# GpSimd's order of work in an attention round, with the round's order of matmuls remade

## What was changed

GpSimd's round goes shift, edge, context ends, widening, mixing, where it went edge, shift, context ends, mixing, widening. The strings of `ORDER` are new: both keep 64 M in a round, with 13 of them in the last three steps, and the four PSUM banks for maxima stay as they were. R stands in steps 3 and 6 (before: 0 and 6), P in step 12 (before: 8), F in step 14 (before: 10), D in step 3 (before: 2), B in step 6 (before: 5). Steps 0 to 6 hold 31 M (before: 36), steps 7 to 12 hold 20 (before: 15). `WSTEPS` is not changed.

```diff
 ORDER = (
-    "MRMMMNMMMMNMXMV", "NMMMMCN", "SMDMSMMSS", "MSVSSXSMM",
-    "MVSMSMMSVMSM", "SSMBSSMM", "SMSMVSMRMXMSM", "VSSSMVSMMM",
-    "MSSSPS", "MSSVSSMMM", "SVSSMSF", "SMXMSMMSS",
-    "VSMSSVS", "SMMMSVTMSS", "MKMSVMSSMMSVMM", "SSSMVSM",
+    "NMVNMCMMM", "NMMMN", "MMMSSSMMS", "MRDMSMSSMVMS",
+    "SMMSVSMMSMM", "SSSSMXMM", "SBRSMVSMMMS", "SVSSMMSM",
+    "VXMMMSSSVS", "SMMSVSS", "MMSMVSMSS", "MVMSMSMSVSX",
+    "MMSMSPXSMS", "SVSMSMMSV", "TSMVSSSKMMMFMM", "MSSSVSMMM",
 )
...
             def iteration(g, qb):
                 it = g * QB + qb
+                cut_shift(it)
                 if qb in EDGES:
                     zero_edge(it, qb)
-                cut_shift(it)
                 if it:
                     add_ends(it - 1)
-                mix_band(g, it, qb)
                 if it < LAST:
                     for k in range(RUNITS):
                         widen_rel(it + 1, k)
+                mix_band(g, it, qb)
```

## What the kernel has to compute

```python
b, s, d = x.shape                       # 2, 2048, 256; 16 heads of 16; R = 64
dist = jnp.clip(idx[None, :] - idx[:, None], -R, R) + R
pe_k, pe_v = rel_emb_k[dist], rel_emb_v[dist]
q = q / jnp.sqrt(hd)
score = jnp.einsum('bhqd,bhkd->bhqk', q, k) + jnp.einsum('bhqd,qkd->bhqk', q, pe_k)
attn = jax.nn.softmax(score, axis=-1)
ctx = jnp.einsum('bhqk,bhkd->bhqd', attn, v) + jnp.einsum('bhqk,qkd->bhqd', attn, pe_v)
```

## Where the time went without the edit

| what | value |
| --- | --- |
| time, median of 3 runs | 2295.47 us (2281.3 to 2311.24) |
| profiled execution: its time, its span | 2289.69 us, 2288.0 us |
| busy: PE, VectorE (DVE), ScalarE (ACT), GpSimd (POOL) | 2075.3, 1895.7, 1311.1, 672.9 us |
| stretch 1000 to 1850 us: busy DVE, PE, ACT | 728.42, 786.06, 569.11 of 850 us |
| DVE maxima L1195, 2048 of them | 1277.2 us busy |
| POOL mix: L848 x64, L854 x32 | mean 4575 and 4562 ns |
| POOL widening L829 x128 | mean 653 ns |
| DVE weights L1302, L1305, L1308, longest | 508, 1181, 281 ns |
| DVE weights L1314, L1320, L1326, median and longest | 466 and 3168, 306 and 3076, 466 and 3168 ns |

### One profiled run, no edit

How to read it: one execution, slowest core, us unless ns; L and a number is a source line. 1 busy time by engine, 2 the same in 40 slices (tenths; PEclk the granted TensorE clock), 3 DMA queues, 4 the chain that set the end, 5 groups by cost and what they waited for, 6 DMA issues and landing times. The chain is left out here.

```text
span 2288.0 us, 51893 instructions
## 1 busy us (share of the span) xinstructions
PE 2075.3 (91%) x21220; PEld 1192.2 (52%) x21220; DVE 1895.7 (83%) x3489; ACT 1311.1 (57%) x2480; POOL 672.9 (29%) x430
## 2 busy tenths in 40 slices
PE   6989999998999889988999899999989987799997
PEld 3545555454455445544544445555545543566765
DVE  7887878888798888988888898888889840899997
ACT  2305766766676666766766676666666665233332
POOL 4002333333333333433333333333333332122121
PEclk9967988989898998999999898888899888899999
DMA  6852643434343333433443453334333331110110
GB/s 167 235 136 62 151 99 80 104 94 100 81 108 94 85 94 94 96 85 94 116 110 92 101 117 94 85 94 106 87 85 85 78 78 31 42 42 31 42 33 17
DMA packets 193567, 207.20 MB, mean 91 GB/s; under 512 B 14033, under 2 KB 176818, under 8 KB 191666
## 3 DMA queue, kind: packets, MB, share of 16 engines
q1 hardware_dynamic: 192178, 199.70, 34.6%
q0 software_dynamic: 1152, 4.19, 0.8%
HBM read 109.41 MB, written 93.34 MB: 89 GB/s over the span
## 5 line engine op out<-in xcount | busy, mean ns | idle before, releaser
L1195 DVE TENSOR_REDUCE amax<-psA 128x1 f32<-128x512 f32 x2048 | 1277.2, 681 | 230.8 <-PE psA L897 228.8
L1145 ACT ACTIVATE probs<-psS 128x512 f32<-128x512 f32 x1792 | 949.0, 604 | 301.8 <-PE psS L1003 289.0
L897 PE MATMUL psA<-keys,queries 48*128 48x512 f32 x2048 | 674.5, 486 | 38.2 <-DVE amax L1195 37.9
L1003 PE MATMUL psS<-queries,keys 52*128 52x512 f32 (+7 forms) x2176 | 609.9, 414 | 4.8 <-issue 2.3
L920 PE MATMUL psC<-probs,vals 128*32 128x512 f32 (+7 forms) x4352 | 504.6, 552 | 1.2 <-ACT probs L1145 0.7
L1003 PEld LDWEIGHTS psS<-queries,keys 52*128 52x128 f32 (+1 forms) x2176 | 303.9, 195 | 285.3 <-ACT probs L1145 262.6
L897 PEld LDWEIGHTS psA<-keys,queries 48*128 48x128 f32 x2048 | 320.5, 208 | 171.4 <-DVE amax L1195 137.1
L848 POOL TENSOR_TENSOR band_probs<-band_probs,side 128x2048 f32<-128x2048 f32 x64 | 291.4, 4575 | 67.2 <-PE psC L1015 67.2
L1140 ACT ACTIVATE band_probs<-psS 128x512 f32<-128x512 f32 x256 | 138.9, 595 | 265.0 <-PE psS L994 265.0
L835 POOL TENSOR_TENSOR ctx_ends<-ctx_scaled,rel_v_ends 128x256 f32<-128x256 f32 x32 | 20.6, 645 | 543.4 <-DVE ctx_scaled L1231 543.4
L920 PEld LDWEIGHTS psC<-probs,vals 128*32 128x32 f32 (+1 forms) x4352 | 90.1, 104 | 173.3 <-issue 137.1
(11 more groups left out here) (152 smaller groups left out, 1889.5 us busy)
## 6 DMA issues: line engine op xcount, KB each, us to landing
rel_skew<-rel_scores SPq DMA_DIRECT2D x32, 2048.0 KB, 8.2
rel_near<-rel_skew SPq DMA_DIRECT2D x128, 512.0 KB, 8.2
keys<-k_ring SPq DMA_DIRECT2D x48, 256.0 KB, 5.8
queries<-q_parts SPq DMA_DIRECT2D x192, 64.0 KB, 2.3
q_parts<-parts SPq DMA_DIRECT2D x16, 512.0 KB, 5.2
k_ring<-parts SPq DMA_DIRECT2D x12, 512.0 KB, 6.2
x_tok<-in_L_attn_x POOLq DMA_DIRECT2D x8, 512.0 KB, 5.6
ctx_d<-ctx_turned SPq DMA_DIRECT2D x64, 64.0 KB, 2.1
```

Source lines behind the costliest of these rows:

```text
L897: t.matmul(small("M", m, n), qs[r, qb, h // 2, u * P:(u + 1) * P], keys[r, par, h // 2, c0:c0 + NQ], start=True, stop=True).then_inc(small ...
L1003: ins = t.matmul(score("S", it, n, half)[:, o:o + k], keys[r, par, n % 2, c0:c0 + P], qs[r, qb, n % 2, q0:q0 + k], start=True, stop=True, ...
L1145: ins = a.activation(probs[:, probs_slot(it, n), half], src, ACT.Exp)
L1195: v.reduce_max(amax[:, place_of(h) * CH + u, k:k + 1], small("M", m, n), AX.X).then_inc(small_taken, 1)
```

## On the chip

The edit cost 3.8% of the run time.

The changed kernel takes 2374.91 us (median of 4 runs, 2360.4 to 2390.61) where the kernel before takes 2294.43 us (4 runs, 2281.3 to 2311.24). The ratio is 1.0385, with a 95% interval of 1.0317 to 1.0453: slower by about 80 us.

A forecast was written before the change was run, and what follows sets the result against it. The prediction took VectorE as closest to full in the attention rounds, its delays passing to TensorE. 2295 - 64 (waits removed) + 95 (operations held) = 2326 us; forecast 2325 us, range 2240 to 2390.

The forecast's parts named there:

- The waits that the change removes: Edge rounds: TensorE's waits for rel_near and the low part of the shift go, 28.6 + 20.0 + 15.6 = 64 us.
- The operations held: Weight operations at steps 7 to 10 meet GpSimd's mixing; three a round held about 2 us each, 108 us of VectorE more.
- The sign of that: While a mixing operation ran, a VectorE weight operation (median 0.47 us) took 3.16 us; TensorE then sat idle for 2.65 us.
- What a held operation costs: Attention rounds: 4 us more of holds in each of 27 rounds, 108 us of VectorE, counted as 95 us of time.
- 2295 - 64 + 95: Kernel before, less 64 us of removed waits, plus 95 us for held weight operations: 2326 us.
- a tenth of the 108 us lost in slack: Slack was estimated to take a tenth of the 108 us that holds add to VectorE in the attention rounds.
- VectorE is the closest to full: Attention rounds: VectorE, busy 728 of 850 us, hands its delays to TensorE through the four maxima banks.
- The new strings cost nothing else: The new strings were estimated to add no cost beyond the held weight operations.

## Looking back

### Why the prediction was right in its direction and short in its size

The forecast was 2325 us, 30 us slower, in a range of 2240 to 2390, with a change within 2% held likeliest (0.42) and slower by over 2% next (0.38). The changed kernel took 2374.91 us, near the upper end.

**The main cause.** The changed kernel is 80 us slower because GpSimd's three mixing operations, 4.6 us each, now run while VectorE has its operations on the feed-forward weights, and hold them: one that starts while GpSimd mixes ends, in eight of their ten kinds, only with GpSimd's operation. 95 of the 160 start while it mixes, where 33 did before. With the change as it is, but the weight operations moved to steps 5 and 11 to 15, it took 2251.67 us instead of 2374.91. With them left out it took 2219.25, where the kernel before without them took 2294.24. So without the weight operations the change is worth a gain of 75 us. Moving them off most of the mixing saves 123 us; leaving them out saves 156 us, which has their own work in it.

**The waits that the change removes: right.** The forecast was that TensorE's 64 us of waits for rel_near and the shift would go. None is left between 300 and 1900 us. Without weight operations these waits fall from 75.4 us to nothing, and the gain was 75.0 us. Of the 63.0 us between the profiled spans of those two kernels (2282.9 and 2219.9), 54.1 are less idle time of TensorE and 8.9 less busy time.

**The operations held: right.** It was forecast that three a round would be held for about 2 us each, 108 us of VectorE more. The ten kinds of weight operations sum to 205.1 us against 97.0: 108.1 us. Of the kinds that can be held, 73 operations start while the mixing runs, 2.7 in each of 27 rounds. The sign of that was in one stretch of the kernel before, where an operation with a median of 0.47 us took 3.16 us and ended with GpSimd's. The Trainium skill, page "SBUF — State Buffer", section "SBUF: two separate sides", describes such a thing: VectorE and GpSimd share a pair of ports that is locked for a whole instruction, and VectorE wants it in a two-port mode or, against a GpSimd operation that reads SBUF, with two inputs in SBUF. The traces agree in that products, sums and scalar operations on SBUF tiles were held to the end of GpSimd's operation, while the maxima from PSUM kept their 682 ns and the reductions of one SBUF tile their 432 ns. The ports themselves no trace here shows.

**What a held operation costs: this step failed, in size.** The sum was 2295 - 64 + 95, with a tenth of the 108 us lost in slack (which would leave 97, not 95). By the measured gain of 75 us, the term in place of 95 is 155 us. The holds at the steps of the mixing cost more than their length: between the changed kernel with its weight operations moved away and the changed kernel as it is, the weight operations differ by 93.6 us and the times by 123 us. The two profiled spans differ by 138.3 us, of which 35.4 are TensorE's idle time and 102.9 are the same 21220 matmuls taking longer (2201.2 us against 2098.3). The granted clock goes with it, 0.85 against 0.92 over 300 to 1740 us: in one round of after TensorE stood still for 2.1 us behind VectorE and then had half its clock for over ten microseconds. Between 300 and 1740 us the clock was at half for 429 us in the changed kernel and for 229 with the weight operations moved; 184 of the 200 us more follow falls of the clock with at least 1 us of idle time of TensorE in the 5 us ahead. The prediction counted stops and no clock. The Trainium skill, page "TensorE: Matmul & The Clock Gate", section "HAM oscillation — how this bites in real kernels", describes a kernel whose waits for transfers, between pieces of matmul work, leave each next piece to start at the low clock. The trace agrees in the 0.50 behind the stop, which here came from a hold of VectorE and not from a transfer.

**"VectorE is the closest to full": this did not hold for the kernel before.** In the stretch that the prediction read, VectorE was busy for 728 of 850 us, but TensorE for 786. With 97.0 us of VectorE's work left out the kernel before took 2294.24 us, as with it. Its rounds wait for transfers at their start, and there was room for that much. The same room took up holds: with the weight operations moved onto the mixing in the kernel before, the weight operations took 92.4 us more and the kernel 40 us only, as 61 us of the waits for transfers went. In the changed kernel no such wait is left. Even so the first 111.5 us of weight work, held little, cost 32 us only (2251.67 against 2219.25); it is the 93.6 us of holds on top that cost 123.

**"The new strings cost nothing else": not shown, and false with GpSimd's old order.** The new strings with the old order of GpSimd took 2403.19 us without weight operations, 109 us above the old strings. Their waits for rel_near and the shift came to 104.7 us instead of 75.4, but TensorE's idle time grew by 17.2 us only, and 102.2 us are the same matmuls taking longer, at a granted clock of 0.84 instead of 0.89. With GpSimd's new order the new strings took 2219.25 us. That order, the shift first and the mixing last, gains 184 us for these strings without weight operations, and only 26 us with them (2400.55 and 2374.91), as it puts the mixing where it holds them. Which of its two moves gains it was not tried apart. What the old strings would do with GpSimd's new order was not tried either, so the 75 us are the gain of both together, and the strings may still cost something in it: they bring falls of the clock without idle time of TensorE ahead, 177 us at half clock between 300 and 1740 us, where the old strings have 7. Why the low clock lasts up to 20 us after a stop stays open.

### What to carry to other kernels

When work of GpSimd on SBUF tiles is moved in time, list what VectorE does on SBUF tiles in the new place: an operation of 0.4 us can take 3, and the place of either can be the whole difference between a gain and a loss. Price a stop of TensorE in mid-stream above its length, from a stretch of the trace after such a stop, and look at the growth of its busy time for the same matmuls. An engine that is 86% busy need not be the limit: leaving its side work out, in one run, shows whether it is.

### What the runs showed of the hardware

An int32 scalar operation on an SBUF tile is held like the float ones (L1317: median 0.35, longest 4.13 us in after), and so is one of 128x16 elements (L1305: longest 3.81 us). GpSimd was not slowed in turn: the mixing product (L848) has a mean of 4596 ns, 4575 before.

The granted clock also fell in places where TensorE had not stood still. In after, in and behind the near blocks of a round (columns: stretch, its length, busy us of PE, PEld, DVE, ACT and POOL, granted clock, DMA share, GB/s):

```profile
1112.50:1115.00 2.50, 2.46 (x37) 1.70 (x35) 2.50 (x5) 1.35 (x3) 0.00 (x0) 1.00 0.91 187
1115.00:1117.50 2.50, 2.50 (x16) 2.02 (x15) 2.50 (x5) 2.50 (x6) 0.00 (x0) 0.76 0.66 75
1117.50:1120.00 2.50, 2.50 (x16) 2.05 (x16) 1.99 (x5) 1.41 (x3) 0.00 (x0) 0.50 0.00 0
```

The clock fell at 1116.3. Ahead of this fall ran groups of 8 to 16 matmuls of 64 and 128 columns with products of 512 columns between them, and in the last 2 us products of 512 and 384 columns.

The falls between 300 and 1740 us, and the time at half clock that follows them, by whether TensorE was idle for at least 1 us in the 5 us ahead of the fall:

| strings, GpSimd's order | weight operations | falls without, us at half | falls with, us at half |
| --- | --- | --- | --- |
| old, old (before) | steps 7 to 12 | 1, 7 | 33, 290 |
| old, old | left out | 1, 7 | 28, 321 |
| new, old | left out | 26, 130 | 22, 317 |
| new, new (after) | steps 7 to 12 | 36, 191 | 25, 239 |
| new, new | steps 5 and 11 to 15 | 31, 174 | 14, 55 |
| new, new | left out | 35, 177 | 8, 51 |

Every kernel with the new strings has the falls without idle time, with or without weight operations. With GpSimd's new order, where the waits for rel_near and the shift are gone, most of the others are gone too (8 where there were 22), and with the holds part of them is back (25). The kernel with both new and no weight operations is still the fastest of all. What in the strings brings the falls without idle time was not tested.
